# Two graph layers on one core: layer 0 split by source column, layer 1 unrolled with its self term in the diagonal, low parts made a whole block at a time

## The diff under test

- Layer 0 is split by source column: columns 0 to 3 stay native (32 blocks), columns 4 to 7 are split (32 blocks instead of 12).
- The low part of a block is made in one instruction of 2048 elements a partition, into the memory of the block itself; a slot comes free when TensorE has used it, no longer when the low part is made. There are six half-block buffers for high parts (four before), and 20 early slots of 1 MB (19 before), 12 of them for the whole run.
- The row sums of the last panel are taken from eight extra loads of 1 MB in row layout, summed by ScalarE with an accumulating copy; its blocks are then loaded again when they are used. Loads of 1 MB become 149 (130 before).
- Layer 1 is unrolled. Its beta term, and layer 0's identity in the last panel, are added to the diagonal of the block by VectorE, so the matmuls with the identity go.

The core of the diff:

```diff
-SPLIT = {(7, I) for I in range(8)} | {(6, I) for I in (1, 3, 5, 7)}
-NHI, NLO = 4, 4
+NHI = 6
+WHOLE = 4
+FROM_ROWS = 7
+STAGING_SLOTS = 3
+LATE_Y_SLOTS = 2
+EARLY_SLOTS = 3
...
+AGAIN = {(4, 0), (5, 0), (5, 1)} | {(6, I) for I in range(4)} | {(7, I) for I in range(6)}
+FILLS = {6: [], 5: [0], 4: [1], 3: [2], 2: [3], 1: [], 0: [], 7: []}
+CHUNKS_IN = {4: 2, 5: 2, 6: 4}
...
+        self.whole = layer == 0 and J < WHOLE
...
+        low_blocks = sb("low_blocks", [P, SLOTS, BLOCK], f32r)   # same address as blocks
-        lo_a = sb("lo_a", [P, NLO, HALF], f32r)
...
-                if "split" in l.waits:
-                    sync.wait_ge(lo_ready, l.waits["split"])
+                if "half" in l.waits:
+                    sync.wait_ge(half_used, l.waits["half"])
...
+            def sum_chunk(l):
+                act.wait_ge(block_in[l.slot], l.arrived)
+                nc.scalar.activation(slot_of(l.slot), slot_of(l.slot), ACT.Copy,
+                                     accum_out=chunk_sum[:, l.I - FROM_ROWS, l.chunk % 2, l.chunk // 2:l.chunk // 2 + 1]).then_inc(chunks_done, 1)
...
-            def lo_half(q, h, slot, static):
-                vec.wait_ge(hi_ready, 2 * q + h + 1)
-                nc.vector.tensor_tensor(lo_a[:, (2 * static + h) % NLO, :], slot_of(slot)[:, h * HALF:(h + 1) * HALF],
-                                        hi_part, ALU.subtract).then_inc(lo_ready, 1)
             def lo_use(u):
-                for h in range(2):
-                    lo_half(u.index, h, u.load.slot, u.index)
+                first = 2 * u.index % NHI
+                vec.wait_ge(hi_ready, 2 * u.index + 2)
+                nc.vector.tensor_tensor(low_of(u.load.slot), slot_of(u.load.slot),
+                                        hi_a[:, first:first + 2, :].bitcast(f32).rearrange("p a b -> p (a b)"),
+                                        ALU.subtract).then_inc(lo_ready, 1)
...
+            def late_diagonal(u):
+                own = diagonal(u.load.slot)
+                vec.wait_ge(block_in[u.load.slot], u.load.arrived)
+                if u.layer == 0:
+                    added = ident_wide
+                else:
+                    vec.wait_ge(beta_ready, u.I + 1)
+                    added = beta_diagonal[:, :].rearrange("p (k c) -> p k c", k=T)
+                nc.vector.tensor_tensor(own, own, added, ALU.add).then_inc(diagonal_ready, 1)
...
-                    if J == LAST:
-                        pe.wait_ge(self_ready, s + 1)
-                        for k in range(T):
-                            nc.tensor.matmul(acc[:, k * P:(k + 1) * P], self_f[:, k * F:(k + 1) * F], ident[:, :],
-                                             start=False, stop=False)
...
-            with pe.Fori(0, NP // 2 - 1) as r:
-                layer1_step(2 * r + 2, 0)
-                layer1_step(2 * r + 3, 1)
+            for n, u in enumerate(flow):
+                if u.layer == 0:
+                    layer0_block(u)
+                else:
+                    ...
+                    block_split(u, accumulator(u.I), hi_x[:, u.J, :], lo_x[:, u.J, :], u.J == ORDER[0], u.completes is not None)
+                if n >= 1 and flow[n - 1].completes is not None:
+                    project(flow[n - 1].completes)
```

More of the change, by code:

```diff
@@ L30 @@
 HALF = T // 2 * B
+BLOCK = T * B
+FROM_ROWS = 7
 SLOTS = 12
[L32 to L49, removed]
-SPLIT = {(7, I) for I in range(8)} | {(6, I) for I in (1, 3, 5, 7)}
-SPLIT_Y = sorted({J for J, I in SPLIT})
-NHI, NLO = 4, 4
+STAGING_SLOTS = 3
+LATE_Y_SLOTS = 2
+EARLY_SLOTS = 3
+CHUNK_SLOTS = 3
+RECENT = 3
+NHI = 6
+WHOLE = 4
+STORES = 2
 EPS = 1e-5
@@ L57 @@
 LAST = NP - 1
-FINAL = [I for I in range(LAST) if LAST - I <= KEEP[LAST]] + [I for I in range(LAST) if LAST - I > KEEP[LAST]]
-STORES = 2
-SPARE = 4
+SAVE_AT, SCALE_AT = 1, 2
+ROWS_BEHIND = 5
+SPLIT_AHEAD, LATE_Y_AHEAD = 3, 6
+DIAGONAL_AHEAD, BETA_AHEAD = 2, 6
+COPY_OUT = 2
+RESIDUAL, STATS, MOMENTS, SHIFT = 4, 5, 6, 8
+NORMALISE, SPLIT_X1 = 10, 12
+STATS1, MOMENTS1, SHIFT1, NORMALISE1, STORE1, BIAS1 = 8, 10, 12, 13, 15, 14
+AGAIN = {(4, 0), (5, 0), (5, 1)} | {(6, I) for I in range(4)} | {(7, I) for I in range(6)}
@@ L76, in __init__ @@
         self.waits = {}
[L79 to L104, removed]
@@ L107, in layer0_loads, with sequence @@
-def layer0_loads():
+def sequence():
     stages = []
     for t in range(NP):
[L111 to L117, removed]
+        first = [0, 1][:max(t - 1, 0)] if t < LAST else [4, 5]
+        rest = [J for J in range(t) if J not in first] if t < LAST else [LAST - 1]
+        stages.append([Use(0, J, t) for J in first] + [Use(0, t - 1, I) for I in range(t - 1, -1, -1)] + [Use(0, J, t) for J in rest])
+    flow = []
+    for e, I in enumerate(ORDER):
+        flow += [Use(0, J, LAST) for J in FILLS[I]] + [Use(0, LAST, I)]
+        flow[-1].completes = e
+    for s in range(NP):
+        flow += [Use(1, J, s) for J in ORDER]
+        flow[-1].completes = NP + s
+    return stages, flow
@@ new lines, in transfers @@
+def transfers(stages, flow):
+    use_of = {(u.J, u.I): u for u in [u for st in stages for u in st] + flow if u.layer == 0}
+    out = []
+    for t in range(FROM_ROWS):
+        row = [Load(J, t, J, None if (J, t) in AGAIN else use_of[(J, t)]) for J in range(NP)]
+        again = [Load(t - 1, I, None, use_of[(t - 1, I)]) for I in range(t - 1, -1, -1) if (t - 1, I) in AGAIN]
+        out.append(row[:2] + again + row[2:])
+    chunks = [Load(None, I, chunk=c) for I in range(FROM_ROWS, NP) for c in range(2 * T)]
+    for t, count in CHUNKS_IN.items():
+        for n in range(count):
+            out[t].insert(len(out[t]) - 2 * n, chunks.pop(0))
+    assert not chunks
+    here = {(l.J, l.I) for row in out for l in row if l.use}
+    late = [u for st in stages[FROM_ROWS:] for u in st] + flow
+    out.append([Load(u.J, u.I, None, u) for u in late if u.layer == 1 or (u.J, u.I) not in here])
+    return out
@@ L125, in place_blocks @@
 def place_blocks():
[L127 to L131, removed]
+    stages, flow = sequence()
+    load_stages = transfers(stages, flow)
+    uses = [u for st in stages for u in st] + flow
+    whole = split = 0
     for n, u in enumerate(uses):
         u.position = n
-        if u.native:
-            u.index, native = native, native + 1
+        if u.whole:
+            u.index, whole = whole, whole + 1
@@ L136, in place_blocks @@
         else:
             u.index, split = split, split + 1
[L139 to L159, removed]
+    loads = [l for st in load_stages for l in st]
@@ new lines, in place_blocks @@
+    for l in loads:
+        if l.use:
+            l.use.load = l
+    staging_end = next(u.position for u in uses if not u.whole) - SPLIT_AHEAD
+    late_y_end = next(u.position for u in uses if not u.whole) - LATE_Y_AHEAD
+    first_done = next(u.position for u in flow if u.completes == 0)
+    ends = [len(uses) + 1] * SLOTS + [staging_end] * STAGING_SLOTS + [late_y_end] * LATE_Y_SLOTS + [first_done] * EARLY_SLOTS
+    until = dict(enumerate(ends))
+    free = [(s, {}) for s in sorted(until, key=until.get)]
@@ L160, in place_blocks @@
+    dropped, position, chunks = [], 0, 0
+    taken = dict.fromkeys(until, 0)
+    for n, l in enumerate(loads):
+        last = l.use.position if l.use else position
         while True:
-            fits = [f for f in free if last_use < until[f[0]]]
+            fits = [f for f in free if last < until[f[0]]]
             if fits:
                 break
-            if dropped and dropped[0].degree_pos >= 1:
-                d = dropped.pop(0)
-                free.append((d.slot, {"degrees": degree_count(d.I, d.degree_pos)}))
+            if dropped and (dropped[0][2] <= n - RECENT or len(dropped) >= CHUNK_SLOTS):
+                free.append(dropped.pop(0)[:2])
@@ L167, in place_blocks @@
                 continue
-            u = queue[position]
-            b = held[(u.J, u.I)]
-            u.load = b
+            u = uses[position]
+            b = u.load
             position += 1
[L172 to L176, removed]
+            waits = {"whole": u.index + 1} if u.whole else {"half": 2 * u.index + 2}
@@ L185, in place_blocks, with last_reads, two_gnn_layers @@
         l.arrived = 16 * taken[l.slot]
[L186 to L198, removed]
+        if l.chunk is not None:
+            chunks += 1
+            l.index = chunks
+            dropped.append((l.slot, {"chunks": chunks}, n))
+        elif l.use is None:
+            dropped.append((l.slot, {"degrees": degree_count(l.I, l.degree_pos)}, n))
+    def last_reads(first, count, end):
+        here = [l for l in loads if first <= l.slot < first + count]
+        return {"whole": sum(u.whole for u in uses[:end]), "half": 2 * sum(not u.whole for u in uses[:end]),
+                "degrees": max(degree_count(l.I, l.degree_pos) for l in here if l.degree_pos is not None),
+                "chunks": max([l.index for l in here if l.chunk is not None], default=0)}
```

(194 more changed lines are left out.)

487 lines of the change are left out of this document (167 added, 320 removed).

## The computation

```python
def reference(x, adj, W0, b0, W1, b1, beta):              # x 4096x128, adj 4096x4096, float32
    A_hat = adj + eye(4096); deg = A_hat.sum(axis=1)
    d = where(deg > 0, rsqrt(deg), 0)
    x = layernorm(x + ((d[:, None] * A_hat * d[None, :]) @ x) @ W0.T + b0)
    scale = 1 / (adj.sum(axis=1) + beta)
    return layernorm(x + (scale[:, None] * (adj @ x + beta[:, None] * x)) @ W1 + b1)
```

## Where the time went without the edit

| | before |
|---|---|
| time, median of 3 | 507.15 us |
| the profiled execution, its time / its span | 505.63 us / 503.8 us |
| TensorE busy | 432.9 us (86%) |
| VectorE busy | 387.6 us (77%) |
| ScalarE busy | 203.8 us (40%) |
| read from memory | 139.08 MB, 280 GB/s over the span |
| mean granted TensorE clock | 0.978 |

### One profiled run, no edit

The page is one execution under the profiler, slowest core; times in us unless marked ns, Lnnn a source line. Parts: engine busy times, 40 slices in busy tenths (PEclk is TensorE's granted clock), DMA queues, the critical chain, the costliest instruction groups (busy, mean ns, idle before and its releaser), DMA issues.

```text
span 503.8 us, 5325 instructions
## 1 busy us (share of the span) xinstructions
PE 432.9 (86%) x1592; PEld 283.8 (56%) x1592; DVE 387.6 (77%) x517; ACT 203.8 (40%) x282; POOL 79.5 (16%) x90
## 2 busy tenths in 40 slices
PE   0036859989999999999999978999999999999992
PEld 0022424444444444465675765878787878787871
DVE  3979797969492590798977677979797979797972
ACT  1000000000000000331577768778787878787861
POOL 0020202000200200201133333030303030303031
PEclk9999697999999999999999999999999999999997
DMA  8999969396999688544744067468989888989200
GB/s 342 412 421 419 422 237 424 137 416 260 385 420 420 240 322 318 210 168 167 250 168 166 7 246 259 159 244 334 356 342 353 344 349 342 350 347 346 85 21 21
DMA packets 21762, 141.41 MB, mean 281 GB/s; under 512 B 2544, under 2 KB 2800, under 8 KB 5104
## 3 DMA queue, kind: packets, MB, share of 16 engines
q1 hardware_dynamic: 20592, 139.09, 70.3%
q10 hardware_dynamic: 1152, 2.10, 1.1%
HBM read 139.08 MB, written 2.10 MB: 280 GB/s over the span
## 4 chain that ended last, share of the span: by engine, by line
issue 40%; PE 22%; DVE 17%; POOL 13%; DMA 5%; ACT 1%; SPq 1%; POOLq 0%; DVEq 0%
PE bank L761 19%; DVE work L553 11%; POOL rstd L406 5%; DMA blocks<-adj_in 4%; POOL negmean L402 3%; POOL vareps L401 3%; POOL power L393 2%; PE bank L804 2%; DVE lo_a L567 2%; ACT feat L449 1%; DVE work L577 1%; DMA result_slots<-adj_in 1%; DVE scaled L595 1%; SPq L341 1%; DVE self_f L578 1%
## 5 line engine op out<-in xcount | busy, mean ns | idle before, releaser
L427 ACT ACTIVATE hi_a<-blocks 128x1024 fp32r<-128x1024 f32 x152 | 156.2, 1053 | 245.5 <-PE bank L761 204.1
L567 DVE TENSOR_TENSOR lo_a<-blocks,hi_a 128x1024 fp32r<-128x1024 f32 x152 | 180.3, 1217 | 42.1 <-ACT hi_a L427 41.1
L761 PE MATMUL bank<-blocks,scaled 128*128 128x512 f32 x272 | 124.9, 610 | 0.3 <-DVE rowsum L582 0.3
L761 PEld LDWEIGHTS bank<-blocks,scaled 128*128 128x128 f32 x272 | 52.8, 196 | 63.2 <-issue 62.3
L776 PE MATMUL bank<-hi_a,hi_x 128*128 128x512 f32 x192 | 76.0, 396 | 5.1 <-DVE lo_a L567 5.1
L553 DVE TENSOR_TENSOR work<-work,blocks 128x2048 f32<-128x2048 f32 x34 | 77.9, 2290 | 2.8 <-DMA blocks<-adj_in 0.7
L777 PE MATMUL bank<-lo_a,hi_x 128*128 128x512 f32 x192 | 74.8, 389 | 0.0
L778 PE MATMUL bank<-hi_a,lo_x 128*128 128x512 f32 x192 | 74.8, 389 | 0.0
L393 POOL TENSOR_TENSOR power<-clamped,neg_half 128x4 f32<-128x4 f32 x8 | 21.1, 2640 | 211.6 <-DVE clamped L587 211.6
L776 PE MATMUL bank<-hi_a,hi_y 128*128 128x512 f32 x112 | 47.2, 421 | 6.3 <-DVE lo_a L567 5.3
L761 PE MATMUL bank<-result_slots,scaled 128*128 128x512 f32 x88 | 42.7, 631 | 7.1 <-DVE scaled L595 5.3
(11 more groups left out here) (66 smaller groups left out, 375.4 us busy)
## 6 DMA issues: line engine op xcount, KB each, us to landing
blocks<-adj_in SPq DMA_DIRECT2D x109, 1024.0 KB, 6.7
result_slots<-adj_in SPq DMA_DIRECT2D x12, 1024.0 KB, 7.9
staging_slots<-adj_in SPq DMA_DIRECT2D x9, 1024.0 KB, 15.1
feat<-x_in SPq DMA_DIRECT2D x8, 256.0 KB, 15.3
out<-work ACTq DMA_DIRECT2D x8, 256.0 KB, 2.1
b_sb<-b_in SPq DMA_DIRECT2D x2, 256.0 KB, 17.7
w_sb<-w0t_in SPq DMA_DIRECT2D x1, 64.0 KB, 18.6
w_sb<-w_in SPq DMA_DIRECT2D x1, 64.0 KB, 18.1
```

The lines of the kernel that those rows point to most:

```text
L427: nc.scalar.activation(hi_a[:, buf, :], slot_of(slot)[:, h * HALF:(h + 1) * HALF], ACT.Copy).then_inc(hi_ready, 1)
L567: nc.vector.tensor_tensor(lo_a[:, (2 * static + h) % NLO, :], slot_of(slot)[:, h * HALF:(h + 1) * HALF], hi_part, ALU.subtract).then_inc(l ...
L761: last = nc.tensor.matmul(bank[u.I][:, :], scaled[:, u.J, k * F:(k + 1) * F], slot_of(u.load.slot)[:, k * B:(k + 1) * B], start=opens(u.I) ...
```

## Timing with the edit

New time over old: 1.1285, so slower.

The kernel became slower: 572.53 us, the median of 4 runs (568.20 to 574.07), against 507.22 us for the kernel before beside it. The ratio is 1.1285, with a 95% interval of 1.1243 to 1.1327. The execution profiled after is the fastest of the four, 568.20 us; its span is 566.4 us.

A forecast was written before the change was run, and what follows sets the result against it. TensorE was taken to set the pace where the change acts. Gains of 14, 8 and 3 us made 25 us; less 5 us for stalls left 20 us net, forecasting 487 us, range 472 to 499 us.

The forecast's parts named there:

- The cheaper matmuls: Layer 0's twenty blocks going from native to split save 14 us; layer 1 gives 8 us from identity matmuls, 3 us from waits.
- The stalls: VectorE's added low parts in layer 1 and at the change of layers: 5 us taken back from the gains.
- a little less: Whole-block low parts start TensorE later, making the 20 us net gain a little less; no separate size given.
- low parts and row sums meet on VectorE in stages 5 and 6: Layer 0: each stage needs 35 to 40 us of VectorE, against 30 to 35 us of TensorE.
- the way to a slower kernel: Later free slots and low parts behind degree sums starve TensorE in stages 5 to 7, 10 us each: 512 us; slower 0.10.
- The change of layers: Four layer norms meet the low parts there; its stalls share the 5 us taken back.
- The extra loads: 19 extra loads, some 48 us at 2.5 us each, fit into gaps where transfers ran at 160 to 250 GB/s.
- slots come free only after TensorE's use: Part of the slower case: later free slots help starve TensorE in stages 5 to 7, each by 10 us.

## Afterwards

### Why the prediction was wrong

The main cause: the change makes the low part of a block in one piece, and TensorE may start on the block only when all of it is there. With the low parts put back to halves, and nothing else, the kernel took 522.6 us instead of 572.5: 50 of the 65 us that the change cost. It works together with a second cause, ScalarE's stop at the layer norm in each step of layer 1: with that stop moved away and the low parts left whole the kernel took 530.8 us.

**The cheaper matmuls** (14 us in layer 0, 8 us from the matmuls with the identity, 3 us from waits in layer 1) were a sound term. With halves, with layer 1's normalising moved three half blocks later, and with most of the row sums' additions of rows 5 and 6 left out, the kernel took 490.1 us, 15.8 us below the kernel before beside it. Stage 5 then took 31.0 us instead of 35.2 for the same ten blocks, 0.71 us less for each of six split ones, where the prediction had 0.70. A step of layer 1 is then 22.7 us instead of 25.0, a gain of 2.2 us in each of eight steps, where the prediction counted 11 us in all; layer 1 starts 8.3 us earlier. The last of the three leaves some 31 us of needed VectorE work out, so 490 us is no version to be had; with the first two alone the kernel took 507.5 us, the time of before.

**The stalls** were the step that failed: the prediction took 5 us back for VectorE's extra work and called whole-block low parts "a little less". It weighed each engine's sum of work in a step and left out how long the chain takes to start again once it has stopped. Once in each step of layer 1 ScalarE stands at the normalising until the layer norm's shift (a small term that VectorE and GpSimd compute) is there. Before the change it stood 2.8 us, and 3.5 us after the shift TensorE had a half block again; TensorE stood 0.75 us. After the change ScalarE stands 4.9 us, two high halves, two pieces of the normalising and the whole low part lie between the shift and the restart, 6.1 us, and TensorE stands 3.8 us: its waits for low parts grew from 10.4 to 63.4 us in the whole execution, and a step from 25.0 to 29.6 us. With halves the restart is at 3.3 us again, though ScalarE still stands 5.3 us, and a step takes 24.8 us. If instead ScalarE comes to the normalising three half blocks later, it stands about 1 us, and the kernel takes 530.8 us with the low parts still whole. Either end of the wait cures most of it; both together make a step without idle time on TensorE. In the kernel before, the wait was there and cost almost nothing: what the change did was to make it long enough to empty TensorE's stock. Why ScalarE's own wait grew from 2.8 to about 5 us, no run separates.

**The clock** was not in the sum. After a stall of 3.8 us eight matmuls ran 0.43 us apart instead of 0.23, which is 1.6 us more a step; with stalls of 0.75 us (before) and 1.4 us (halves) the granted clock stayed at 1.00. The Trainium skill, "TensorE: Matmul & The Clock Gate", Part 1, lists two states of the clock gate, 1.2 and 2.4 GHz; the trace agrees, with a granted clock of 0.50 from 433.2 to 436.4 us, where the starts lie 0.43 us apart, and 1.00 in front of the stall. So in the step from 409.8 to 438.8 us, which is 6.2 us longer than the 22.74 us without stalls, 3.8 us are the stall, 1.6 us the clock, and 0.8 us remain.

**Layer 0** was foreseen by its mechanism in stage 5 and mis-sized. The prediction saw low parts and row sums meet on VectorE in stages 5 and 6 (35 to 40 us of VectorE a stage; it was busy for 34.4 and 42.4 us, with fourteen of the twenty additional low parts there) and named low parts behind the sums as the way to a slower kernel, with 512 us. The stages took 43.1 and 50.3 us, before 35.2 each; stage 6 has two more blocks than before, some 36 us of work for TensorE. A low part came every 4.4 us, as both kinds of instruction take 2.28 us and alternate, for a block that TensorE does in 2.75 us, and TensorE waited 19.1 us for low parts in the two stages. Totals that nearly balance didn't help, since TensorE takes its blocks in a fixed order: in stage 5 two native blocks stood behind the low parts until 164.8 us. With the additions of the two rows cut short and low parts whole, stage 5 fell to 32.0 us, but stage 6 only to 46.4; layer 1 started 13.5 us earlier, and 15.2 us earlier where the low parts were halves. Halves alone gave layer 0 12.0 us, 10.4 of them behind stage 6, where the layer norms and low parts of layer 0's end meet.

**The change of layers** cost 8 us more than before: from layer 1's first matmul to the first projection behind a step 32.7 us passed before and 40.9 us after, and still 40.6 us in each of the kernels with halves. The prediction had set 5 us aside for this place and all other stalls of VectorE; no run changed the 8 us.

**The extra loads** fitted into gaps only in part. All 19 belong to layer 0. Behind stage 6 the transfers rose from 163 GB/s before to 251 after, and no run shows a cost of that: with low parts by halves this stretch took 74.0 us, before 86.6 (with two more blocks). In stage 6 they rose from 284 to 397 GB/s, with the queues busy for 0.98 of the time, and ScalarE stood 19.1 us at an extra load that had not arrived. In the kernel at 490.1 us they ran at 406 GB/s there, ScalarE stood 14.0 us, and the stage took 43.7 us for some 36 us of TensorE's work. How much of that the loads cost stays open: with the row sums cut short this wait became the next limit (VectorE waited over 5 us for a high part), and no run took it away. That slots come free only after TensorE's use isn't shown as a cost: the runs at 507.5 and 490.1 us keep it.

### What to carry to other kernels

When pieces are merged to save instructions, look at the place where the pipeline restarts, not only at its steady rate: the consumer's wait there grows by all that must now be made before the larger piece is whole (here from 3.3 to 6.1 us), and it shows once the stock in front of the consumer is smaller than the wait. In a chain of engines that work in order, an instruction that waits for another engine should stand behind as much work for the consumer as the wait is long; here moving one such instruction three half blocks later was worth 42 us with whole low parts and 15 us with halves. When one engine feeds another between other work, compare the interval of its results with the other's pace, since totals that balance over a stage still starve an engine that takes its work in a fixed order.

### What the runs showed of the hardware

A small operation of GpSimd took longer the longer the VectorE instruction beside it was. The same addition of 128 x 4 elements took 0.20 us at the end of the kernel, with VectorE idle, 1.09 us beside low parts of half a block, and 2.15 us beside a low part of a whole block, ending (424.28) just after it (424.22). The Trainium skill, "SBUF — State Buffer", section "SBUF: two separate sides", says that a VectorE operation with two inputs from SBUF and a GpSimd operation that reads SBUF exclude each other on a shared port pair, for the whole instruction of the one that starts first; the three durations agree. It didn't decide the time: the way from the moments to the shift was about as long with halves (375.0 to 378.2 us, as the power for the reciprocal root then took 1.80 instead of 1.01 us) as with whole blocks (422.0 to 425.5 us).
